# The last layer of a four-layer sequence model, computed tile by tile in plain fp32

### What does this kernel compute?

```python
emb = silu(_sin_emb(timestep)) @ W_ada + b_ada
scale, shift = jnp.split(emb[:, None, :], 2, axis=-1)
x = _ln(src) * (1.0 + scale) + shift
q = (x @ Wq + bq).reshape(B, S, N_HEAD, HEAD_DIM).transpose(0, 2, 1, 3)
k = (x @ Wk + bk).reshape(B, S, N_HEAD, HEAD_DIM).transpose(0, 2, 1, 3)
v = (x @ Wv + bv).reshape(B, S, N_HEAD, HEAD_DIM).transpose(0, 2, 1, 3)
scores = jnp.einsum('bhqd,bhkd->bhqk', q / math.sqrt(HEAD_DIM), k) + attention_bias
scores = jnp.where(src_mask, -jnp.inf, scores)
probs = softmax(scores, axis=-1)
ctx = jnp.einsum('bhqk,bhkd->bhqd', probs, v).transpose(0, 2, 1, 3).reshape(B, S, D)
x = x + (ctx @ Wo + bo)
h = _ln(x) * g2 + beta2
return x + _gelu2(h @ W1 + b1) @ W2 + b2      # _gelu2(x) = x * sigmoid(1.702 x)
```

### What does the change do?

The last layer works by tiles of 128 rows in plain fp32. GpSimd multiplies the queries of a tile by the four head columns at once; the keys are written to partition blocks by head group, so that one 128x128 matmul gives the scores of one sample for all 16 heads. The value blocks are 36 columns wide for each head group, four of them 0/1 columns whose products are the sums of the probabilities. The context then has rows on the partitions: VectorE divides it, TensorE turns it, and the projection, the residual (x3 against the identity) and the bias row are added up in one PSUM group. Normalisation, FFN and output are done tile by tile. Four tiles' projections and scores are placed in the last eight blocks of the experts; the FFN of half 0 comes ahead of the attention of half 1. The relu banks of the experts go from three to two. The output leaves in 8 transfers instead of 2.

```diff
-        qx = [place(f"qx{st}", [P, BH, H4, S], F32R) for st in range(2)]
-        kx = [place("kx0", [P, 2, BH, 2, S], F32R), kx1]
-        vb0 = place("vb0", [P, BH, P])
-
-        place = region(region_m, region_h)
-        vb = [vb0, place("vb1", [P, BH, P])]
-        pt = [pt0, place("pt1", [P, HG, BH, S])]
-        q_t = [ctx_t, x4_t]
-
-        ffn_h = [sb(f"ffn_h{hv}", [P, C, HALF], at=[region_sc[0] + hv * 4 * C * HALF]) for hv in range(2)]
+        qx = place("qx", [P, 4, J, H4, S])
+        q_s = place("q_s", [P, 4, P])
+        kx = place("kx", [P, 4, HG, P])
+        vb = [place("vb0", [P, BH, HG, VW]), vb1]
...
+            def norm3(t):
+
+                pool.wait_ge(var3_ready, t + 1)
+                power(rstd3[:, t % 4:t % 4 + 1], stat3[:, t % 4, 7:8], 1e-5, rstd3_ready, veps_l3[:, 0, t:t + 1])
...
+            def queries_by_head(t):
+
+                pool.wait_ge(d_late, 16)
+                pool.wait_ge(q_ready, t + 1)
+                if t >= 4:
+                    pool.wait_ge(score_done, t - 3)
+                shape = [P, J, H4, S]
+                pool.tensor_tensor(qx[:, t % 4, :, :, :], by_sample(q_s[:, t % 4, :]).unsqueeze(2).broadcast_to(shape),
+                                   lt("head").unsqueeze(1).unsqueeze(3).broadcast_to(shape), ALU.mult).then_inc(qx_ready, 1)
+
+            def subtract(t):
+
+                pool.wait_ge(smax_ready, t + 1)
+                a = by_sample(sc[:, t % 4, :])
+                pool.tensor_tensor(a, a, per_sample(smax[:, t, :]), ALU.subtract).then_inc(sub_ready, 1)
...
+            def query_key(t):
+
+                act.wait_ge(qk_done, t + 1 if t >= 4 else t // 2 * 2 + 2)
+                act.wait_ge(qk_bias_ready, 1)
+                if t >= 4:
+                    act.wait_ge(qx_ready, t - 3)
+                at = t % 2 * 2 * P
+                qk = bank[QK_BANK[t]]
+                act.activation(q_s[:, t % 4, :], qk[:, at:at + P], ACT.Identity, bias=qk_bias[:, 0:1], scale=SCALE)\
+                    .then_inc(q_ready, 1)
+                act.wait_ge(k_zeroed, 1)
+                if t >= 4:
+                    act.wait_ge(score_done, t - 3)
+                for hg in range(HG):
+                    f = slice(S * hg, S * (hg + 1))
+                    ins = act.activation(kx[f, t % 4, hg, :], qk[f, at + P:at + 2 * P], ACT.Identity, bias=qk_bias[f, 1:2])
+                ins.then_inc(k_ready, 1)
...
+            exps(1)
+            exps(2)
+            exps(3)
+            ctx_out(0)
+            ctx_out(1)
+            ctx_out(2)
+            h4_scale(0)
+            ffn_gelu(0)
+            h4_scale(1)
+            ffn_gelu(1)
+            h4_scale(2)
+            ctx_out(3)
+            ffn_gelu(2)
+            query_key(4)
...
+            def scores(t):
+
+                i = t % 4 * J
+                dve.wait_ge(bias_ready, (t // 4 + 1) * HG)
+                dve.wait_ge(score_done, t + 1)
+                then(dve.tensor_tensor(sc[:, t % 4, :].rearrange("p (b g s) -> p b g s", b=J, g=HG),
+                                       bank[SCORE_BANK[t]][:, :].rearrange("p (b g s) -> p b g s", b=J, g=HG),
+                                       bias[:, t // 4, :, i:i + J, :].rearrange("p g b s -> p b g s"), ALU.add),
+                     score_read, t + 1)
+                dve.tensor_reduce(smax[:, t, :], by_sample(sc[:, t % 4, :]), AX.X, ALU.max).then_inc(smax_ready, 1)
+
+            def transposed(t):
+
+                dve.wait_ge(exp_ready, t + 1)
+                if t >= 4:
+                    dve.wait_ge(ctx_done, t - 3)
+                dve.transpose(pt[:, t % 4, :], sc[:, t % 4, :]).then_inc(pt_ready, 1)
+
+            def divide(t):
+
+                dve.wait_ge(ctx_done, t + 1)
+                if t >= 2:
+                    dve.wait_ge(ctx_turned, t - 1)
+                ps = bank[CTX_BANK][:, 0:HG * VW].rearrange("p (g c) -> p g c", c=VW)
+                link(dve.reciprocal(inv[:, :, :], ps[:, :, S:VW]))
+                out = ctx_tm[:, t % 2, :].rearrange("p (g h f) -> p g h f", g=HG, h=H4)
+                dve.tensor_tensor(out, ps[:, :, 0:S].rearrange("p g (h f) -> p g h f", h=H4),
+                                  inv[:, :, :].unsqueeze(3).broadcast_to([P, HG, H4, DH]), ALU.mult).then_inc(ctx_div, 1)
+
+            def stats4(t):
+
+                dve.wait_ge(x4_done, t + 1)
+                link(dve.bn_stats(stat4[:, t % 4, 0:6], bank[X4_BANK[t]][:, 0:P]))
+                dve.bn_aggr(stat4[:, t % 4, 6:8], stat4[:, t % 4, 0:6]).then_inc(var4_ready, 1)
+
+            def rows4(t):
+
+                dve.wait_ge(var4_ready, t + 1)
+                dve.wait_ge(rstd4_ready, t + 1)
+                dve.tensor_scalar(nrm_tm[:, t, :], bank[X4_BANK[t]][:, 0:P], stat4[:, t % 4, 6:7], rstd4[:, t % 4:t % 4 + 1],
+                                  ALU.subtract, ALU.mult).then_inc(n4_ready, 1)
...
+            def scores(t):
+
+                o = bank[SCORE_BANK[t]]
+                pe.wait_ge(qx_ready, t + 1)
+                if t < 2:
+                    pe.wait_ge(k_ready, 2 * t + 2)
+                elif t < 4:
+                    pe.wait_ge(k_ready, t + 1)
+                    pe.wait_ge(score_read, t - 1)
+                elif t == 4:
+                    pe.wait_ge(k_ready, 5)
+                    pe.wait_ge(x3_ready, T)
+                elif t < 7:
+                    pe.wait_ge(k_ready, t + 2)
+                else:
+                    pe.wait_ge(k_ready, T)
+                    pe.wait_ge(score_read, 5)
+                for j in range(J):
+                    ins = mm(o[:, j * P:(j + 1) * P], qx[:, t % 4, j, :, :], kx[:, t % 4, :, j * S:(j + 1) * S])
+                ins.then_inc(score_done, 1)
+
+            def context(t):
+
+                o, hv = bank[CTX_BANK], t // 4
+                pe.wait_ge(pt_ready, t + 1)
+                pe.wait_ge(v_ready, (hv + 1) * H4 * J)
+                if t:
+                    pe.wait_ge(ctx_div, t)
+                for hg in range(HG):
+                    for j in range(J):
+                        ins = mm(o[j * S:(j + 1) * S, hg * VW:(hg + 1) * VW], pt[:, t % 4, j * P + hg * S:j * P + (hg + 1) * S],
+                                 vb[hv][:, t % 4 * J + j, hg, :])
+                ins.then_inc(ctx_done, 1)
...
+            def x4(t):
+
+                pe.wait_ge(ctx_t_ready, t + 1)
+                o = bank[X4_BANK[t]][:, 0:P]
+                mm(o, ctx_t[:, t % 2, :], lt("wo"), True, False)
+                mm(o, x3_t[:, t * P:(t + 1) * P], ident, False, False)
+                mm(o, ones[0:1, 0:1].broadcast_to([1, P]), wo_row[:, :], False, True).then_inc(x4_done, 1)
...
-                if g == SLOT_BLOCKS + 8:
-                    n3_turn(0)
-                for st in range(2):
-                    if g == SLOT_BLOCKS + 9 + 2 * st:
-                        queries(0, st)
-                    if g == SLOT_BLOCKS + 10 + 2 * st:
-                        keys(0, st)
-                if g == SLOT_BLOCKS + 13:
+                if g == SLOT_BLOCKS + 3:
+                    wo_bias()
+                if g == SLOT_BLOCKS + 6:
+                    for t in range(4):
+                        n3_turn(t)
+                if g in (SLOT_BLOCKS + 7, SLOT_BLOCKS + 8):
+                    query_key(2 * (g - SLOT_BLOCKS - 7))
+                    query_key(2 * (g - SLOT_BLOCKS - 7) + 1)
+                if g == SLOT_BLOCKS + 9:
+                if g in (SLOT_BLOCKS + 11, SLOT_BLOCKS + 12, SLOT_BLOCKS + 13, SLOT_BLOCKS + 14):
+                    scores(g - SLOT_BLOCKS - 11)
-            pe.wait_ge(eo_ready, NBLK)
-            for part in range(2 * HG):
-                scores(0, part)
-            prob_sums(0)
-            context(0, 0)
-            n3_turn(1)
-            context(0, 1)
-            for st in range(2):
-                queries(1, st)
-                keys(1, st)
-            for part in range(3):
-                scores(1, part)
-            project(0)
+            context(0)
+            context(1)
+            ctx_turn(0)
+            x4(0)
+            context(2)
+            ctx_turn(1)
+            x4(1)
+            context(3)
+            ctx_turn(2)
+            x4(2)
+            n4_turn(0)
+            ffn_up(0)
+            n4_turn(1)
+            ffn_down(0)
+            ffn_up(1)
+            ctx_turn(3)
+            n4_turn(2)
+            ffn_down(1)
+            x4(3)
+            ffn_up(2)
+            n3_turn(4)
+            ffn_down(2)
+            query_key(4)
+            n4_turn(3)
+            ffn_up(3)
+            n3_turn(5)
+            query_key(5)
+            n3_turn(6)
+            ffn_down(3)
+            query_key(6)
+            n3_turn(7)
+            query_key(7)
```

More of the change, by code:

```diff
@@ L412, in _ @@
             returned(1)
[L413 to L416, removed]
+            for t in range(T):
+                sp.wait_ge(out_ready, t + 1)
+                sp.dma_start(out_d[:, t:t + 1, :], out_tm[:, t:t + 1, :]).then_inc(d_out, 16)
```

(287 more changed lines are left out.)

415 lines of the change are left out of this document (91 added, 324 removed).

### What does the profiler show before the change?

The page is one execution under the profiler, slowest core; times in us unless marked ns, Lnnn a source line. Parts: engine busy times, 40 slices in busy tenths (PEclk is TensorE's granted clock), DMA queues, the critical chain, the costliest instruction groups (busy, mean ns, idle before and its releaser), DMA issues.

```text
span 271.0 us, 5028 instructions
## 1 busy us (share of the span) xinstructions
PE 208.9 (77%) x1730; PEld 170.0 (63%) x1730; DVE 122.5 (45%) x377; ACT 103.1 (38%) x270; POOL 97.8 (36%) x116
## 2 busy tenths in 40 slices
PE   2699799949998008999996996994781686939995
PEld 1567567636856007999896996784681456826474
DVE  2351555757251433412001183560458499688611
ACT  1357112300303104565565672886011025550631
POOL 4000322251044580577774784685131100231100
PEclk9999999985866656999999997999555596757999
DMA  6999999895006029999889895001200000000011
GB/s 198 189 373 387 385 385 363 285 312 219 2 0 194 11 83 349 369 378 351 258 242 376 274 330 185 19 19 39 70 0 1 2 0 1 2 0 2 0 39 41
DMA packets 28619, 45.63 MB, mean 168 GB/s; under 512 B 3114, under 2 KB 11050, under 8 KB 28338
## 3 DMA queue, kind: packets, MB, share of 16 engines
q1 hardware_dynamic: 25186, 41.29, 44.6%
q0 software_dynamic: 1472, 3.03, 3.1%
q10 hardware_dynamic: 1936, 0.99, 2.5%
HBM read 40.76 MB, written 4.54 MB: 167 GB/s over the span
## 4 chain that ended last, share of the span: by engine, by line
PE 57%; DVE 17%; POOL 7%; DMA 6%; ACT 6%; issue 5%; SPq 1%; DVEq 0%; POOLq 0%
PE bank L1179 52%; DMA xg<-xg_rows 3%; POOL rstd L438 2%; DVE recip L1086 2%; DMA early<-in_early 1%; POOL y_rows L468 1%; ACT vb L647 1%; PE bank L1248 1%; ACT hid L614 1%; DVE sc L1073 1%; DVE sc L1069 1%; POOL xg_rows L459 1%; PE bank L1341 1%; POOL sums L438 1%; DVE pt L1081 1%
## 5 line engine op out<-in xcount | busy, mean ns | idle before, releaser
L614 ACT ACTIVATE hid<-bank,b_col 128x128 f32<-128x128 f32 x120 | 34.1, 370 | 24.2 <-PE bank L1179 24.2
L468 POOL DMA_INDIRECT y_rows<-eo,back_u x30 | 29.4, 981 | 29.7 <-ACT eo L623 25.2
L1179 PE MATMUL bank<-xg_t,l_w 128*128 128x128 f32 x240 | 34.3, 291 | 1.4 <-ACT xg_t L603 1.4
L1179 PEld LDWEIGHTS bank<-xg_t,l_w 128*128 128x128 f32 x240 | 31.5, 204 | 4.2 <-ACT xg_t L603 2.2
L1179 PE MATMUL bank<-l_w,hid 128*128 128x128 f32 x240 | 32.1, 277 | 1.1 <-ACT hid L614 1.1
L437 POOL TENSOR_SCALAR veps<-stat 128x1 f32<-128x1 f32 (+1 forms) x20 | 4.5, 224 | 78.5 <-DVE stat L809 63.4
L1179 PE MATMUL bank<-kx,qx 64*128 64x64 f32 x128 | 23.1, 360 | 10.0 <-ACT vb L647 3.9
L1179 PEld LDWEIGHTS bank<-l_w,hid 128*128 128x128 f32 x240 | 29.2, 192 | 1.7 <-ACT hid L614 1.6
L1179 PE MATMUL bank<-early 128*128 128x128 f32 x154 | 25.9, 314 | 5.2 <-DMA early<-in_early 5.2
L1179 PEld LDWEIGHTS bank<-early 128*128 128x128 f32 x154 | 22.7, 222 | 11.3 <-issue 6.1
L1179 PEld LDWEIGHTS bank<-kx,qx 64*128 64x128 f32 x128 | 22.2, 284 | 11.6 <-issue 7.6
(11 more groups left out here) (209 smaller groups left out, 370.9 us busy)
## 6 DMA issues: line engine op xcount, KB each, us to landing
l_w<-in_w SPq DMA_DIRECT2D x60, 256.0 KB, 4.3
l_w<-in_wi SPq DMA_DIRECT2D x32, 256.0 KB, 6.0
l_w<-in_wo SPq DMA_DIRECT2D x32, 256.0 KB, 6.4
bias<-in_fside SPq DMA_DIRECT2D x1, 2048.0 KB, 10.5
xg<-xg_rows SPq DMA_DIRECT2D x2, 709.5 KB, 7.0
late<-in_late SPq DMA_DIRECT2D x1, 1026.0 KB, 8.2
yk<-y_rows SPq DMA_DIRECT2D x2, 512.0 KB, 4.1
xg_rows<-xg ACTq DMA_DIRECT2D x1, 967.5 KB, 15.7
```

What stands on the lines that cost most here:

```text
L468: pool.indirect_dma_start(y_d[hv][:, :], bass.IndirectOffsetOnAxis(ap=back_u[:, hv, k:k + 1], axis=0), eo[:, g % EO, :], None).then_inc(d_ ...
L614: act.activation(hid[:, g % HID, w], bank[HID_BANK[g % 3]][:, w], ACT.Relu, bias=b1_col[:, hv, c, k:k + 1]).then_inc(relu_ready, 1)
L1179: return pe.matmul(out, lhsT, rhs, start=start, stop=stop)
```

### What were the times without the change?

| | |
|---|---|
| time, median of 3 runs | 272.3 us (270.78 to 277.13) |
| the profiled execution: time, span | 272.78 us, 271.0 us |
| TensorE matmul busy | 208.9 us (77%) |
| VectorE busy | 122.5 us (45%) |
| ScalarE busy | 103.1 us (38%) |
| GpSimd busy | 97.8 us (36%) |
| mean granted TensorE clock | 0.842 |

### What happened to the run time?

New time over old: 1.063, so slower.

The changed kernel took 289.19 us (median of 4 runs, 287.73 to 294.17) and the kernel before 274.49 us (270.78 to 277.13): a difference of 14.7 us, where 263 us was forecast. For the change that is 288.7 us against 271.5 us, 17.2 us more, a ratio of 1.063 with a 95% interval of 1.052 to 1.075.

| | before | after |
|---|---|---|
| span | 271.0 us | 285.9 us |
| last expert matmul ends | 184.1 us | 197.1 us |
| from there to the end | 86.9 us | 88.8 us |
| mean granted clock | 0.842 | 0.809 |
| VectorE busy | 122.5 us | 109.0 us |

A forecast was written before the change was run, and what follows sets the result against it. The prediction took the serial tail after the last expert block, with TensorE and VectorE waiting on each other, as the bound; -17 + 5 - 5 + 8 = -9 us gave 263 us, range 249 to 277.

The forecast's parts named there:

- The scores of half 0 leave the tail: Tail after the last expert block: only half 0's last transposes remain there, so about 17 of 24 us leave the path.
- The expert stage ends 5 us later: Expert stage: 3.5 us of added score matmuls, 1.6 us back from narrower projections, 3 us stall at half 0's early transposes.
- The wide reciprocals shrink: Attention chain in the tail: two 256-wide reciprocals of 1.8 us each become 16-column ones, 5 us less.
- The chain by tile: Tail: contexts sharing a bank wait for divisions, GpSimd power per tile, two more table loads of 1.28 us; 8 us more.
- The strongest way to the other side: Tail: short pieces idle TensorE, clock near half, queue waits line up; second half costs 15 us more, 278 us; slower: 0.18.

### Why was the prediction wrong?

The changed kernel took 289.2 us against 274.5 us, where 263 us was forecast with a range of 249 to 277. The main cause is the granted clock of TensorE in the tail behind the expert blocks. Cut into short pieces by tile, with pauses for VectorE, ScalarE and GpSimd, TensorE fell to 1.2 GHz (granted clock 0.50), and the dense FFN of half 1 stayed there. With 55 matmuls whose results nothing reads put into those pauses, the changed kernel took 277.3 us, and its tail 76.3 us in place of 88.8. Two further kernels, both with the key copies moved to VectorE (below), differ by 71 such matmuls and one wait: they took 282.6 us and 264.6 us (ratios to the kernel before 1.045 and 0.972), and their tails last 89.2 and 71.5 us in the profiled executions, 17.7 us apart. So the clock costs 12 us at least and about 18 us by the second pair, about as much as the whole slowdown (14.7 us by the medians, 17.2 us by the times behind the ratio). With the clock mostly held and the key copies moved, the new form took 264.6 us against 271.3 us, a ratio of 0.972 (0.959 to 0.984). Extra matmuls in the kernel before were not tried; its tail too had 0.50 in places, so what the same remedy is worth there stays open.

The steps of the prediction, one by one:

- *The scores of half 0 leave the tail, 17 us less.* Right. From the last expert matmul to the last transpose of half 0's probabilities it was 28.1 us (184.1 to 212.2) and is 6.2 us (197.1 to 203.3): 21.9 us less. Counted from 188 us, where the scores started and the forecast began, it is 18 us; the rest is a wait of 3.9 us before them that went too.
- *The expert stage ends 5 us later.* Mis-sized: it ends 13.0 us later (184.1 to 197.1 us). It was made of 2 us of net matmuls and a stall of 3 us, and held nothing for ScalarE. The keys now go to four partition blocks by copies of 32x128 at 0.36 us each, and eight of them in a row hold back the relu of the next block. With the 16 copies on VectorE the stage ended 6.7 us earlier and the kernel took 282.6 us, 6.6 us less by the medians. What is left, 6.3 us, is near the 5 forecast. The stall at the early transposes is real, 7.7 us in all against 2.8 us before and so 4.9 us more where 3 were forecast, but moving the work two blocks later gave only 2.3 us (286.9 us), within the uncertainty.
- *The wide reciprocals shrink, 5 us less.* The row agrees in kind: 0.22 us for 16 columns in place of 1.7 us for 256, and 1.9 us busy in all in place of 6.9. It was not tested by itself.
- *The chain by tile (contexts that wait for each division in one bank, a power on GpSimd for each tile, two more table loads) costs 8 us.* This is the step that failed: the 8 us were set without working and held nothing for the clock. The whole tail was to be 14 us shorter and is 1.9 us longer at the clock it got. With 21.9 us gone with the scores and the 5 us forecast for the reciprocals, that leaves about 29 us for this term, an estimate. With the clock mostly held, and the key copies moved, the tail is 15.4 us shorter (71.5 against 86.9), which leaves about 11.5 us. So the sum of the tail came out near the forecast only for a clock that the changed kernel did not have. The two more table loads are there (three of 1.28 us in the tail, where the kernel before had one).
- *The strongest way to the other side: clock near half and queues that line up, 15 us more, 278 us.* That is what came about, with 12 to 18 us for the clock; with the 8 us by which the expert stage was mis-sized it passes the upper end of the range. It was given too little weight (slower had a chance of 0.18). The profile before already showed the clock at 0.62 and 0.50 from 185 to 215 us, where TensorE waited for others, and at 0.96 in the last 26 us. A change that cuts that last dense part into tiles and puts waits just before it puts that 0.96 at stake.

The Trainium skill, page "TensorE: Matmul & The Clock Gate", Part 1, says that the throttled clock is the default and that activity releases it. The runs agree in the main: adding activity alone gave the clock back. But dense work did not always restore it soon. In the changed kernel TensorE is busy without a pause from 264 us on and has 0.50 up to 282 us:

```profile
264.00:267.00 3.00, 3.00 (x13) 0.50 0.02 5
267.00:270.00 3.00, 3.00 (x13) 0.50 0.00 0
270.00:273.00 3.00, 3.00 (x12) 0.50 0.07 22
273.00:276.00 3.00, 3.00 (x14) 0.50 0.00 0
276.00:279.00 3.00, 3.00 (x13) 0.50 0.07 22
279.00:282.00 3.00, 3.00 (x15) 0.50 0.07 22
```

(stretch, length, busy time of TensorE and records, granted clock, DMA share, GB/s).

Open: why it stayed low that long there, and came back after about 6 us of dense work at 220 us in the same execution (with the key copies moved it was the other way round: half 0's FFN stayed at 0.50 from 208 to 226 us, and half 1's got the clock back after about 6 us); and how the 6.3 us that remain in the expert stage divide between the transposes, the queries from GpSimd and the added matmuls.

### What carries over to other kernels?

Before pricing a restructured tail, write the granted clock of each stretch beside it, and price the matmuls of a stretch that will have pauses in front of it at the lower level as well; here the FFN of half 1 took 19.8 us at the lower level (263.7 to 283.5 us), and 12.1 us with the 55 extra matmuls (259.0 to 271.1 us). When work is placed into the gaps of a bound stage, add it up for every in-order queue that feeds that stage: narrow copies by partition block took as long each as full-width ones, and those ahead of the relu cost 6.7 us of the stage, more than the 3.6 us of score matmuls that they served. Cheap extra matmuls in the pauses test the clock as a cause in one run, and too few of them gave a kernel with two different times (272.9 us once, about 280 us three times).

### What did the hardware show that was not expected?

- 18 us of matmuls without a pause (264 to 282 us) did not bring the granted clock back from 0.50, while about 6 us did so at 215 to 221 us. In another kernel of the same form, with the key copies on VectorE, 17.5 us (208.3 to 225.8 us) did not either.
- Pauses of 0.37 to 0.41 us did not keep the clock up: with 55 extra matmuls in the tail it fell from 1.00 to 0.50 at 207 us, 3.6 us after a dense run of them.
- Short pauses seem to decide which clock the tail gets: with 55 extra matmuls (and the key copies on VectorE) the time was 272.9 us once and 279.3 to 280.1 us three times, with 16 more placed in pauses of 0.4 to 0.6 us it was 262.1 to 266.3 us.
- A ScalarE copy from PSUM of 32x128 took 0.36 us, one of 128x128 0.37 to 0.40 us: a quarter of the partitions saved nothing. Four such narrow copies in a row took 1.46 us, four relus of 128x128 1.14 us.
